# Rows fetched by hand in two edge passes: one engine's share becomes a whole tile, and rows are addressed by byte offsets

### What does this kernel compute?

```python
# layer 0: relational convolution (3 edge types)
hr = jnp.einsum('ni,rio->rno', x, weight)
msg = hr[rel_type, src] * norm[:, None]
x = _layernorm(x + relu(segment_sum(msg, dst, num_segments=12500)))
# layer 1: messages of source, destination and edge features
msg_in = jnp.concatenate([x[src], x[dst], edge_attr_64], axis=-1)
messages = silu(msg_in @ W1 + b1) @ W2 + b2
aggregated = segment_sum(messages, dst) / clip(count, 1)
# gate, transform, layer norm, residual, layer norm over the nodes follow
```

### Which lines change?

- Pass two: ScalarE fetches the whole of its tile, 128 rows a body in eight portions of 20, 16 (six times) and 12 rows, one portion behind each activation; the portion of 20 is fetched behind the last activation of the body before. GpSimd's gather of 64 rows is left out.
- Both passes: a row fetched by hand is addressed by a byte offset in a flat view of the table, not by a row number.
- The offsets are made at the start of pass one, by two more multiplications on VectorE over the list of all hand rows (12,544 numbers in one partition; the list was 12,288 long), and the list for pass two is stored in HBM (`hand_at`), from where pass two loads its portions. SyncE and ScalarE wait for both multiplications before their first rows.

```diff
--- before.py
+++ after.py
@@ -21,6 +21,7 @@
 AX = mybir.AxisListType
 F32 = mybir.dt.float32
 I32 = mybir.dt.int32
+U8 = mybir.dt.uint8
 BF16 = mybir.dt.bfloat16
 RMAX = bass.bass_isa.ReduceOp.max
 
@@ -38,8 +39,7 @@
 STEPS = 8
 BY_HAND = 2
 SP_SHARES = (28, 28, 24, 24, 24)
-ACT_SHARES = (12, 12, 12, 12, 8, 8)
-ACT_ROWS = sum(ACT_SHARES)
+ACT_SHARES = (20, 16, 16, 16, 16, 16, 16, 12)
 HALF = 4
 HC = HALF * GROUP
 GROUPS = -(-EDGES // GE)
@@ -53,6 +53,7 @@
 CH = 7
 CHUNKS = BLOCKS // CH
 UW = D + 1
+ROW_BYTES = 4 * D
 BANK = 512
 CREDIT = P
 
@@ -80,28 +81,29 @@
     return s == STEPS - 1 and i is not BODIES
 
 
-def tiles_of(i, s, by_hand_too=0):
+def tiles_of(i, s):
 
     if by_hand(i, s):
-        return GROUP - BY_HAND + by_hand_too
+        return GROUP - BY_HAND
     return LAST_TILES if is_last(i, s) else GROUP
 
 
-def landed(i, s, by_hand_too=0):
-
-
-    per_body = STEPS // RING * GROUP - (BY_HAND - by_hand_too if s % RING == RING - 1 else 0)
-    return 16 * (per_body * i + GROUP * (s // RING) + tiles_of(i, s, by_hand_too))
-
-
-def by_row(nc, eng, engine, table, idx, rows, to, done):
+def landed(i, s):
+
+
+    per_body = STEPS // RING * GROUP - (BY_HAND if s % RING == RING - 1 else 0)
+    return 16 * (per_body * i + GROUP * (s // RING) + tiles_of(i, s))
+
+
+def by_row(nc, eng, engine, table, offsets, rows, to, done):
 
 
     _, picked = nc.values_load_multi_w_load_instructions(
-        idx, engines=[engine], min_val=0, max_val=table.shape[0] - 1,
+        offsets, engines=[engine], min_val=0, max_val=(table.shape[0] - 1) * ROW_BYTES,
         skip_runtime_bounds_check_because="the rows of the table bound the inputs' node numbers")
-    for r, row in zip(rows, picked):
-        eng.dma_start(to[r:r + 1, :], table[ds(row), :]).then_inc(done[r % len(done)], 16)
+    flat = table.rearrange("n f -> (n f)").bitcast(U8).rearrange("(o b) -> o b", o=1)
+    for r, at in zip(rows, picked):
+        eng.dma_start(to[r:r + 1, :].bitcast(U8), flat[:, ds(at, ROW_BYTES)]).then_inc(done[r % len(done)], 16)
 
 
 def wait_apart(eng, sem, value, passed):
@@ -294,7 +296,7 @@
                     ranges()
 
 
-def phase_relational(nc, keep, meta, wts, hand, hr, update_weights):
+def phase_relational(nc, keep, meta, wts, hand, hand_at, hr, update_weights):
 
 
 
@@ -312,8 +314,8 @@
         S_x = b.sb("S_x", [P, GE])
         G = [b.sb(f"G{i}", [P, GE]) for i in range(RING)]
         GH = b.sb("GH", [P, BY_HAND * P])
-        hand_src, hand_typ = (b.sb(f"hand_{n}", [1, BY_HAND * BODIES * P], I32) for n in ("src", "typ"))
-        hand_idx = hand_src
+        hand_src, hand_typ = (b.sb(f"hand_{n}", [1, BY_HAND * (BODIES + 1) * P], I32) for n in ("src", "typ"))
+        hand_idx = hand_typ
         acc, acc_x = ps[:, 0:D], ps[:, 512:512 + D]
         iota_ps = ps[:, 4 * BANK:4 * BANK + P]
         w2T_sb = b.sb("w2T_sb", [P, D])
@@ -342,6 +344,7 @@
         step_done = b.sem("step_done")
         iota_ready = b.sem("r_iota_ready")
         hand_loaded, hand_ready, hand_free = b.sem("hand_loaded"), b.sem("hand_ready"), b.sem("hand_free")
+        hand_stored = b.sem("hand_stored")
         hand_sp = [b.sem(f"hand_sp{i}") for i in range(4)]
         hand_act = [b.sem(f"hand_act{i}") for i in range(4)]
         passed = keep["passed"]
@@ -368,19 +371,21 @@
 
         @block.sync
         def _(sp):
-            sp.dma_start(hand_src[:, :], hand[0:1, 0:BY_HAND * BODIES * P]).then_inc(hand_loaded, 16)
-            sp.dma_start(hand_typ[:, :], hand[1:2, 0:BY_HAND * BODIES * P]).then_inc(hand_loaded, 16)
+            sp.dma_start(hand_src[:, :], hand[0:1, :]).then_inc(hand_loaded, 16)
+            sp.dma_start(hand_typ[:, :], hand[1:2, :]).then_inc(hand_loaded, 16)
             for to, of in loads:
                 sp.dma_start(to, of).then_inc(weights_loaded, 16)
             sp.wait_ge(split, 6)
             sp.dma_start(keep["bias"][:, :], parts[:, :, :, :].rearrange("o a s f -> o (a s) f")).then_inc(bias_loaded, 16)
             sp.wait_ge(bias_loaded, 16)
-            sp.wait_ge(hand_ready, 1)
+            sp.wait_ge(hand_ready, 3)
+            sp.dma_start(hand_at, hand_src[:, :]).then_inc(hand_stored, 16)
             with sp.Fori(0, BODIES) as i:
                 wait_apart(sp, hand_free, i + 1, passed)
                 for r in range(0, P, 16):
                     by_row(nc, sp, mybir.EngineType.SP, hr, hand_idx[0:1, ds(2 * i * P + r, 16)], range(r, r + 16),
                            GH[:, 0:P], hand_sp)
+            sp.wait_ge(hand_stored, 16)
 
         @block.scalar
         def _(act):
@@ -389,7 +394,7 @@
                 act.dma_start(w_sb[m][:, :], wts[ds(h), :, :].rearrange("o p c -> (o p) c")).then_inc(w_loaded[m], 16)
 
             load(0, 0)
-            act.wait_ge(hand_ready, 1)
+            act.wait_ge(hand_ready, 3)
             act.wait_ge(folded, 2)
             nc.scalar.activation(keep["w2b"][:, :], fold_ps[:, 0:2 * D], ACT.Copy)
             nc.scalar.activation(whole[:, 0, :], fold_ps[0:1, 2 * D:4 * D], ACT.Copy).then_inc(b2b_ready, 1)
@@ -455,6 +460,9 @@
             dve.wait_ge(hand_loaded, 32)
             nc.vector.scalar_tensor_tensor(out=hand_idx[:, :], in0=hand_src[:, :], scalar=float(NREL), in1=hand_typ[:, :],
                                            op0=ALU.mult, op1=ALU.add).then_inc(hand_ready, 1)
+            dve.wait_ge(hand_ready, 1)
+            nc.vector.tensor_scalar(hand_idx[:, :], hand_idx[:, :], float(ROW_BYTES), None, ALU.mult).then_inc(hand_ready, 1)
+            nc.vector.tensor_scalar(hand_src[:, :], hand_src[:, :], float(ROW_BYTES), None, ALU.mult).then_inc(hand_ready, 1)
             dve.wait_ge(weights_loaded, 16 * len(loads))
             nc.vector.tensor_copy(b2_all[:, :], b2_sb[:, :].to_broadcast([P, P])).then_inc(b2_all_ready, 1)
             nc.vector.tensor_copy(whole[:, 1, :], keep["bgt"][0:1, :]).then_inc(split, 1)
@@ -740,7 +748,7 @@
         ST_x = b.sb("ST_x", [P, GE])
         G = [b.sb(f"mG{i}", [P, GE]) for i in range(RING)]
         GH = b.sb("mGH", [P, BY_HAND * P])
-        hand_rows = [b.sb(f"mhand_rows{i}", [1, n], I32) for i, n in enumerate((P, ACT_ROWS))]
+        hand_rows = [b.sb(f"mhand_rows{i}", [1, n], I32) for i, n in enumerate((P, P))]
         pre = [b.sb(f"pre{i}", [P, GE]) for i in range(2)]
         A = [b.sb(f"A{i}", [P, GROUP, UW]) for i in range(2)]
         h_ps = [ps[:, 0:GE], ps[:, GE:2 * GE]]
@@ -784,13 +792,6 @@
                         in_offset=bass.IndirectOffsetOnAxis(ap=meta_sb[s // HALF][:, 0, col:col + 1], axis=0),
                     ).then_inc(gathered[s % RING], 16)
 
-            def gather_half(s):
-                col = (s % HALF) * GROUP + GROUP - 1
-                nc.gpsimd.indirect_dma_start(
-                    out=GH[0:P - ACT_ROWS, P:2 * P], out_offset=None, in_=hs,
-                    in_offset=bass.IndirectOffsetOnAxis(ap=meta_sb[s // HALF][0:P - ACT_ROWS, 0, col:col + 1], axis=0),
-                ).then_inc(gathered[s % RING], 16)
-
             def step(i, s, g):
                 if s % HALF == 0:
                     m = s // HALF
@@ -798,10 +799,6 @@
 
                 wait_apart(pool, h_added, g + 1, passed)
                 gather(s, tiles_of(i, s))
-                if by_hand(i, s):
-
-                    wait_apart(pool, hand_free, i + 1, passed)
-                    gather_half(s)
 
             in_bodies(pool, step)
 
@@ -838,8 +835,18 @@
 
             load(0, 0)
             act.sem_inc(silu_done, 2)
-            act.dma_start(hand_rows[1][:, :], hand[0:1, 2 * P - ACT_ROWS:2 * P]).then_inc(hand_loaded[1], 16)
+            act.dma_start(hand_rows[1][:, :], hand[0:1, P:2 * P]).then_inc(hand_loaded[1], 16)
             act.wait_ge(a_ones, 2)
+
+            def take(share, i):
+
+                if share == 0:
+                    wait_apart(act, hand_free, i + 1, passed)
+                    wait_apart(act, hand_loaded[1], 16 * (i + 1), passed)
+                first, n = sum(ACT_SHARES[:share]), ACT_SHARES[share]
+                by_row(nc, act, mybir.EngineType.Activation, hs, hand_rows[1][0:1, first:first + n], range(first, first + n),
+                       GH[:, P:2 * P], hand_act)
+
             def step(i, s, g):
                 act.wait_ge(h_added, RING + g + 1)
                 nc.scalar.activation(A[s % 2][:, :, 0:D], pre[s % 2][:, :].rearrange("p (u f) -> p u f", u=GROUP),
@@ -847,18 +854,16 @@
                 m = s // HALF
                 if s % HALF == 1 and not (i is BODIES and m == 1):
                     load(2 * i + m + 1, 1 - m)
-                if s < len(ACT_SHARES) and i is not BODIES:
-                    if s == 0:
-                        wait_apart(act, hand_free, i + 1, passed)
-                        wait_apart(act, hand_loaded[1], 16 * (i + 1), passed)
-                    first, n = sum(ACT_SHARES[:s]), ACT_SHARES[s]
-                    by_row(nc, act, mybir.EngineType.Activation, hs, hand_rows[1][0:1, first:first + n],
```

(21 more changed lines are left out.)

### What did one profiled run look like?

How to read it: one execution, slowest core, us unless ns; L and a number is a source line. 1 busy time by engine, 2 the same in 40 slices (tenths; PEclk the granted TensorE clock), 3 DMA queues, 4 the chain that set the end, 5 groups by cost and what they waited for, 6 DMA issues and landing times. The chain is left out here.

```text
span 8121.1 us, 169772 instructions
## 1 busy us (share of the span) xinstructions
PE 4790.3 (59%) x27831; PEld 4375.5 (54%) x27832; DVE 3718.8 (46%) x8514; ACT 666.1 (8%) x776; POOL 5939.2 (73%) x6202
## 2 busy tenths in 40 slices
PE   5334444444444444444566777777777777777777
PEld 3333333334444444444566666666666676777764
DVE  4333333434444444444544444444444455555557
ACT  1000000000000000000111111111111111111115
POOL 4777777777777777777277777777777777777776
PEclk7566556666666666666788888888888898989988
DMA  4222222222222222222544444444444444444442
GB/s 164 57 57 57 57 57 57 57 57 57 57 57 57 57 57 57 57 58 56 158 131 139 131 140 132 135 141 129 141 129 141 138 132 140 131 137 129 141 128 82
DMA packets 446938, 811.13 MB, mean 100 GB/s; under 512 B 176709, under 2 KB 237222, under 8 KB 443974
## 3 DMA queue, kind: packets, MB, share of 16 engines
q0 software_dynamic: 195392, 398.98, 19.1%
q1 hardware_dynamic: 157942, 342.43, 12.5%
q10 hardware_dynamic: 92562, 61.01, 2.5%
HBM read 756.89 MB, written 44.98 MB: 99 GB/s over the span
## 5 line engine op out<-in xcount | busy, mean ns | idle before, releaser
L355 POOL DMA_INDIRECT G<-hr,idx x3029 | 2871.9, 948 | 979.3 <-issue 955.3
L782 POOL DMA_INDIRECT mG<-hs,mmeta_sb x3029 | 2858.9, 944 | 951.6 <-issue 915.8
L501 PE MATMUL ps<-G,S 128*128 128x128 f32 x6064 | 1267.8, 394 | 1776.5 <-DMA G<-hr,idx 1374.2
L501 PEld LDWEIGHTS ps<-G,S 128*128 128x128 f32 x6064 | 1191.5, 301 | 1844.4 <-issue 1096.6
L998 PE MATMUL ps<-Hd,ST 128*128 x6256 | 1021.9, 330 | 961.1 <-DVE ST L881 955.7
L998 PEld LDWEIGHTS ps<-Hd,ST 128*128 128x128 f32 x6256 | 936.5, 237 | 1118.0 <-issue 1118.0
L426 DVE TENSOR_SCALAR S<-ps,rel,w_sb 128x128 f32<-128x128 f32 x3128 | 1033.3, 407 | 14.3
L964 DVE TENSOR_TENSOR pre<-ps,mG 128x1024 f32<-128x1024 f32 (+1 forms) x391 | 465.6, 1191 | 1194.7 <-DMA mG<-hs,mmeta_sb 987.8
L1004 PE MATMUL ps<-A,mS 128*128 128x129 f32 x6256 | 819.7, 287 | 0.2 <-ACT A L845 0.2
L1004 PEld LDWEIGHTS ps<-A,mS 128*128 128x128 f32 x6256 | 795.8, 205 | 0.4 <-ACT A L845 0.4
L992 PE MATMUL ps<-w1e_sb,ea 128*128 128x256 f32 x3128 | 755.2, 385 | 53.6 <-DMA ea<-in_edges 51.0
(11 more groups left out here) (130 smaller groups left out, 2676.1 us busy)
## 6 DMA issues: line engine op xcount, KB each, us to landing
dst_all<-in_dst_row SPq DMA_DIRECT2D x391, 512.0 KB
ea<-in_edges SPq DMA_DIRECT2D x391, 256.0 KB
GH<-hr SPq DMA_DIRECT2D x6144, 0.5 KB
GH<-hr ACTq DMA_DIRECT2D x6144, 0.5 KB
mGH<-hs SPq DMA_DIRECT2D x6144, 0.5 KB
mGH<-hs ACTq DMA_DIRECT2D x3072, 0.5 KB
G<-hr,idx POOLq DMA_INDIRECT x3029
mG<-hs,mmeta_sb POOLq DMA_INDIRECT x3029
```

Of the source, the lines that this page charges most:

```text
L355: nc.gpsimd.indirect_dma_start(out=G[s % RING][:, u * P:(u + 1) * P], out_offset=None, in_=hr, in_offset=bass.IndirectOffsetOnAxis(ap=idx[ ...
L501: last = nc.tensor.matmul(out, onehot[:, u * P:(u + 1) * P], rows, start=(u == 0), stop=(u == GROUP - 1))
L782: nc.gpsimd.indirect_dma_start(out=G[s % RING][:, u * P:(u + 1) * P], out_offset=None, in_=hs, in_offset=bass.IndirectOffsetOnAxis(ap=meta ...
```

### How long did it take before?

| | us |
|---|---|
| median of 3 runs | 8119.03 (8116.29 to 8122.98) |
| the profiled execution | 8122.93 |
| its span in the trace | 8121.1 |
| POOL (GpSimd) busy | 5939.2 (73%) |
| PE (TensorE matmul) busy | 4790.3 (59%) |
| DVE (VectorE) busy | 3718.8 (46%) |
| ACT (ScalarE) busy | 666.1 (8%) |

### What was expected?

The prediction took GpSimd to bound both edge passes: 8119.0 us, less 57.9 for the half gathers left out, plus 14 for two multiplications holding GpSimd, gives 8075 us, range 8058 to 8092.

### What happened to the run time?

The edit saved 0.56% of the run time.

The changed kernel takes 8074.32 us (median of five runs, 8065.15 to 8079.52) beside 8119.03 us before; the ratio is 0.9944, with a 95% interval of 0.9930 to 0.9959. That is 45 us less. The profiled executions differ by as much, with a span of 8075.5 us for 8121.1. First the page after: the span, and the busy time of each engine.

The account below looks back on a forecast made before the run.

Parts of the forecast that it names:

- GpSimd sets the pace: Both edge passes: GpSimd bounds them; in pass two each of 3029 full gathers occupies 1.26 us and everything else follows.
- Main cause: Pass two: leaving out GpSimd's 64-row gather in 48 bodies saves 43.3 us busy and 14.6 us of issue, 57.9 us.
- No cost on ScalarE: Pass two: with activation, 16 rows take ScalarE 7.4 us and 20 rows 9.0 us, below a step's 9.8 us.
- The prediction's way to a slower kernel: ScalarE, pass two: byte-offset rows cost 0.6 us instead of 0.39, kernel about 8407 us; chance of any slower result 0.04.
- No gain from the cheaper rows: Rows fetched: byte offsets save register work on each row but gain nothing, since GpSimd sets the pace.
- The multiplications hold GpSimd: Start of pass one: two VectorE multiplications, estimated at 6.8 us each, hold GpSimd's gathers and add 14 us.
- The sum: Whole kernel: 8119.0 - 57.9 + 14 = 8075 us, range 8058 to 8092; chance of faster 0.91.

### Why was the prediction right?

**GpSimd sets the pace: right.** The prediction took GpSimd, which issues one indirect DMA for each tile of 128 rows, as the bound of both edge passes. After the change pass two still is a chain of 3029 gathers of 944 ns with 0.30 us between them, in 3781.4 us; GpSimd's waits for VectorE's add are 10.7 us in all, 35 times at most 0.3 us, which is the issue time that lies before every gather.

**Main cause, 58 us from 48 half gathers: right.** The prediction took 43.3 us busy and 14.6 us of issue, 57.9 us. Pass two from first to last gather became 58.2 us shorter. With the whole tile on ScalarE alone, without byte offsets, the same stretch became 58.4 us shorter and the kernel 61 us faster (ratio 0.9923, 0.9909 to 0.9936). Over the five traces the stretch is 3839.6 and 3843.0 us with the half gathers and 3781.2, 3781.4 and 3784.7 us without them, so the gain is known to some 3 us, and the agreement within 0.3 us is luck. A gather of 64 rows cost 903 ns and one of 128 rows 944 ns, so the half gather was nearly the price of a whole one.

**No cost on ScalarE: right.** The prediction held that a portion of rows and an activation end within a step. 16 rows by number and an activation take 7.4 us where a step lasts 9.8 us, and by byte offset 6.4 us. Twenty rows with the activation, which the prediction put at 9.0 us (8.9 by its own terms), took 8.0 us by byte offset. The prediction's way to a slower kernel, a row by byte offset at 0.6 us instead of 0.39, did not come: it costs 0.33 to 0.35 us.

**No gain from the cheaper rows: right.** The prediction expected none from rows by byte offset, as GpSimd sets the pace. This is the point of the change where a gain seems plausible and none arrives. Waits of TensorE in pass one, from 150 to 3900 us (us in total, times, longest), before:

```profile
PE ps L501 <- DMA G<-hr,idx: 1351.5, 227, 8.2
...
PE ps L501 <- DMA GH<-hr: 353.9, 47, 15.2
```

and after:

```profile
PE ps L509 <- DMA G<-hr,idx: 1664.2, 281, 8.5
...
PE ps L509 <- DMA GH<-hr: 54.3, 8, 9.6
```

In pass one 64 rows of ScalarE went from 30.4 to 26.0 us, and 128 rows of SyncE from 62.4 to 51.2 us, as the timeline shows (start us, duration us), before:

```profile
201.20 62.38 SPq L104 DMA_DIRECT2D GH<-hr  x128
```

and after:

```profile
146.24 51.21 SPq L106 DMA_DIRECT2D GH<-hr  x128
```

SyncE had paused 14 to 15 us between two bodies even before. TensorE's waits for rows by hand fell from 353.9 to 54.3 us. Its waits for GpSimd's gathers rose by 313 us, and pass one from third to last gather was 2.5 us shorter in the trace. GpSimd itself had waited little for others: in the same window its idle time with another releaser than issue was 23.7 us before and 8.2 us after, nearly all of it in pieces of 0.3 us, the usual issue time. With byte offsets alone the kernel was 8 us slower than before (ratio 1.0010, 1.0001 to 1.0019).

**The multiplications hold GpSimd: right, with 12 us for 14.** The prediction estimated 6.8 us for each and took their sum, 13.6 us rounded up to 14, as delay. (The usual gather is 0.94 us in the row that it names, not 0.95; nothing hangs on it.) They take 6.68 us each. The third gather of pass one starts 26.7 us after the first, for 14.7 us before: 12.0 us. VectorE's long operations end 13.6 us later than before, counted from the start of the first, as two multiplications are added and the first operation has grown by 0.27 us; but the third gather now starts 1.26 us after their end, for 2.87 us before. Before, the first gather still needed 1.3 us behind the long operation, and the second came after it; now the first gather ended at 129.24, 0.14 us after the first multiplication (129.10), and only the second was left. With the multiplications on ScalarE, 10.64 us each, the third gather started 15.0 us after the first, so the hold comes from VectorE's operation. VectorE's operations that build TensorE's matrices from PSUM, eight in 2.64 us, held none: the gather beside them took 0.94 us.

The Trainium skill, Advanced Engine Details and Errata, VectorE Performance Modes, Mode Summary, says that VectorE's second SBUF port is shared with GpSimd and that a mode of two elements a cycle through two ports and GpSimd's instructions block each other. The traces agree with it: the multiplication of 12,544 elements takes 6.68 us, 1.9 elements a ns, and holds the gather. The Trainium skill, GPSIMD Engine Reference, Key points, names VectorE's instructions with two SBUF inputs as well; the traces agree, as the operation with two such inputs runs at half that rate (13.21 us) and holds the gather too. That it is the port, and not another thing that VectorE and GpSimd share, was not tried by itself.

**The sum: right.** 8119.0 - 57.9 + 14 gave 8075 us; measured 8074.3 us. That the two are within 1 us is luck, as the interval is 12 us wide either way. By the traces it is -58.2 + 12.0 = -46.2 us, with +0.6 us from all other stretches. Those are single terms of up to 7 us that cancel; why they differ from one trace to the next is open (the first gather started 6.9 us later than before even where only the whole tile went to ScalarE, and the start was the same). The net result hides a change of which one part alone gained 61 us and the other alone cost 8 us by the clock; that their sum, 53 us, is above the 45 us of both together lies within the intervals, which are 7 to 12 us wide either way.

### What carries over to other kernels?

Where an engine is busy from end to end with instructions of a nearly fixed price, count the instructions taken from it, not the rows or bytes: 48 half gathers were worth 58 us. Making a helper cheaper buys nothing while the engine that sets the pace does not wait for it; the waits of the others only change their name, here TensorE's from rows by hand to gathers. Look at one-time preparation too: a list in one partition, worked on by VectorE while GpSimd should start, cost 12 us for two multiplications, and moving them to ScalarE gave that back in the trace.

### What did the runs show of the hardware?

- An indirect gather costs GpSimd 0.90 us for 64 rows and 0.94 us for 128, with 0.30 us of issue behind either.
- A VectorE operation between SBUF tiles in one partition, of 12,544 elements (6.68 or 13.21 us), held a GpSimd gather under way. The gather ended 0.14 us behind one such operation, with the next already begun, 0.95 us behind another, and 1.3 us behind the one of 12.94 us before. ScalarE's operation on the same tile, 10.64 us long, held none, nor did VectorE's operations that read PSUM (eight in 2.64 us).
- Fetching a row by a byte offset instead of a row number took ScalarE 0.33 to 0.35 us for 0.39 us in pass two and 0.41 for 0.475 us in pass one, and SyncE 0.40 us for 0.49 us in pass one.
